# A two-layer attention and gated-MLP kernel: in layer 1's gate pass, the down projection of a block's first half is issued one chunk later

### What does this kernel compute?

```python
def _L1_ffn_ref(x, w_gate, w_up, w_down):            # x: 4 x 1024 x 256, hidden width 1024
    h = silu(x @ w_gate) * (x @ w_up)
    h_sparse = _sparsify_2to4(h)                     # of each 4 neighbours keep the 2 largest by magnitude
    return h_sparse @ w_down

x = L0_attn_x
...                                                  # layer 0
xn = _layernorm(x)
s = _L1_attn_ref(xn, L1_attn_W_attn, L1_attn_b_attn, L1_attn_W_proj, L1_attn_b_proj)
g = _silu(_L1_ffn_ref(xn, L1_ffn_w_gate, L1_ffn_w_up, L1_ffn_w_down))
x = x + s * g
```

### Which lines change?

In layer 1, the down projection of the first half of the block before stands behind chunk ("h", 1, 0) instead of ("h", 0, 3), so behind the first hidden chunk of the next half. The second half's place, ("h", 1, 3), is as before, and layer 0 keeps both of its places.

```diff
     passes = [(0, 0), (0, 1)] + ([(1, 0)] if sparse else [])
-    TURN_AFTER, DOWN_AFTER = ("h", 1, 1), [("h", half, NCH - 1 if sparse else NCH - 2) for half in range(2)]
+    TURN_AFTER, DOWN_AFTER = ("h", 1, 1), [("h", 1, 0), ("h", 1, 3)] if sparse else [("h", half, 1) for half in range(2)]
```

### What did one profiled run look like?

One profiled execution on the slowest core, in us unless ns is written; L12 is line 12 of the kernel. 1 busy time (PEld: TensorE's weight loads), 2 busy tenths in 40 slices (PEclk: granted clock), 3 DMA queues, 4 the chain that ended last, 5 costly groups with the idle time before them and its releaser, 6 DMA issues.

```text
span 1612.7 us, 52082 instructions
## 1 busy us (share of the span) xinstructions
PE 1491.4 (92%) x22426; PEld 966.3 (60%) x22426; DVE 1257.1 (78%) x1923; ACT 940.6 (58%) x1354; POOL 482.4 (30%) x647
## 2 busy tenths in 40 slices
PE   3999998999999999887999999985899999999996
PEld 3877775555555555446888888874455555555543
DVE  6665646898988988827888888886699898898861
ACT  4654453776776766673444444430477677676674
POOL 2454541235334344341000000000133433433434
PEclk9999998999999999999999999997799999999999
DMA  3468712433514425013122112235542451442401
GB/s 114 128 166 185 191 67 68 109 72 103 127 48 130 102 64 173 3 56 123 34 80 79 61 66 80 76 72 106 82 124 58 105 127 44 127 105 60 105 4 53
DMA packets 119973, 148.21 MB, mean 92 GB/s; under 512 B 10720, under 2 KB 92768, under 8 KB 119392
## 3 DMA queue, kind: packets, MB, share of 16 engines
q1 hardware_dynamic: 119744, 144.88, 34.6%
HBM read 93.19 MB, written 50.86 MB: 89 GB/s over the span
## 4 chain that ended last, share of the span: by engine, by line
PE 79%; DVE 12%; issue 3%; DMA 2%; ACT 2%; POOL 1%; SPq 0%; POOLq 0%; DVEq 0%; ACTq 0%
PE ps L1486 15%; PE ps L1528 14%; PE ps L1550 14%; PE ps L807 13%; PE ps L844 10%; DVE max_in L1378 5%; PE ps L818 4%; PE ps L1490 3%; PE ps L1464 3%; PE ps L829 2%; ACT a_probs L1350 1%; PE ps L1454 1%; PE ps L776 1%; DVE f_hT L477 1%; DVE f_beats L692 1%
## 5 line engine op out<-in xcount | busy, mean ns | idle before, releaser
L1378 DVE TENSOR_REDUCE max_in<-ps 128x2 f32<-128x1024 f32 (+3 forms) x768 | 702.6, 948 | 136.7 <-PE ps L1486 81.8
L1350 ACT ACTIVATE a_probs<-ps 128x1024 f32<-128x1024 f32 (+3 forms) x768 | 599.9, 809 | 268.7 <-PE ps L1528 265.8
L1486 PE MATMUL ps<-a_stack 96*32 96x512 bf16 (+5 forms) x5736 | 423.5, 331 | 30.4 <-DVE max_in L1378 18.8
L1528 PE MATMUL ps<-a_stack 99*32 99x512 bf16 (+3 forms) x6144 | 389.1, 330 | 10.0 <-DMA a_stack<-maxT 3.8
L1550 PE MATMUL ps<-a_probs,a_v 128*17 128x512 f32 (+3 forms) x3072 | 321.9, 492 | 2.7 <-ACT a_probs L1350 0.9
L1486 PEld LDWEIGHTS ps<-a_stack 96*32 96x32 bf16 (+1 forms) x5736 | 162.3, 97 | 236.7 <-issue 94.8
L807 PE MATMUL ps<-f_xT,f_up 128*128 128x512 f32 (+1 forms) x1152 | 289.8, 403 | 12.2 <-DVE f_xT L637 4.4
L1283 POOL TENSOR_SCALAR_AFFINE_SELECT a_probs<-a_probs 128x512 f32<-128x512 f32 x256 | 166.4, 650 | 379.1 <-ACT a_probs L1350 379.1
L807 PEld LDWEIGHTS ps<-f_xT,f_up 128*128 128x128 f32 (+1 forms) x1152 | 213.9, 189 | 67.6 <-DVE f_hid L656 6.7
L1490 PE MATMUL ps<-causal,ident_b 128*32 128x128 bf16 (+1 forms) x3820 | 216.0, 221 | 0.0
L1528 PEld LDWEIGHTS ps<-a_stack 99*32 99x32 bf16 x6144 | 134.6, 97 | 121.5 <-DVE max_in L1378 33.9
(11 more groups left out here) (99 smaller groups left out, 1315.3 us busy)
## 6 DMA issues: line engine op xcount, KB each, us to landing
a_stack<-qk_parts SPq DMA_DIRECT2D x384, 128.0 KB
qk_parts<-f_parts SPq DMA_DIRECT2D x32, 768.0 KB, 5.9
values<-f_v_out SPq DMA_DIRECT2D x16, 544.0 KB, 4.3
a_v<-values SPq DMA_DIRECT2D x64, 136.0 KB, 2.8
gate<-f_g_out SPq DMA_DIRECT2D x16, 512.0 KB, 3.0
a_g_in<-gate SPq DMA_DIRECT2D x32, 256.0 KB, 3.8
f_x_in<-in_x SPq DMA_DIRECT2D x8, 512.0 KB, 4.9
a_x_old<-in_x SPq DMA_DIRECT2D x16, 256.0 KB, 2.9
```

The lines of the kernel that those rows point to most:

```text
L1350: nc.scalar.activation(probs[:, at:at + 2, 0:w], pair_at(("E", no), w), ACT.Exp).then_inc(exp_done, 1)
L1378: nc.vector.tensor_reduce(max_in[:, gn % 2, piece, 2 * p:2 * p + 2, i], pair_at(("M", no), w), AX.X, ALU.max).then_inc(max_taken, 1)
L1486: ins = nc.tensor.matmul(out[c:c + strip], q_stack[g][0:PRODUCTS, head, i * P + c:i * P + c + strip], k_stack[g][0:PRODUCTS, head, piece * ...
L1528: ins = nc.tensor.matmul(out[c:c + VW], k_stack[g][0:PRODUCTS + MAXROWS, head, j * P + c:j * P + c + VW], q_stack[g][0:PRODUCTS + MAXROWS, ...
```

### How fast was the old version?

| | us |
|---|---|
| time, median of 3 runs | 1622.4 (1620.88 to 1622.73) |
| the profiled execution: its time | 1614.49 |
| the profiled execution: its span | 1612.7 |
| TensorE busy (matmul) over the span | 1491.4 (92%) |
| VectorE busy | 1257.1 (78%) |
| ScalarE busy | 940.6 (58%) |
| GpSimd busy | 482.4 (30%) |
| from 850 to 1060 us (inside layer 1's gate pass): TensorE | 203.89 of 210 |
| the same stretch: VectorE | 181.64 of 210 |
| the same stretch: ScalarE | 95.59 of 210 |

### What happened to the run time?

New time over old: 0.9936, so faster.

| | before | after |
|---|---|---|
| time, median of 4 executions each | 1621.64 (1619.47 to 1622.73) | 1610.41 (1609.38 to 1612.2) |
| ratio | | 0.9936, 95% interval 0.992 to 0.9952 |
| span of the profiled execution | 1612.7 | 1608.5 |
| its mean granted TensorE clock | 0.975 | 0.975 |

The two traces differ by 4.2 us only.

What follows compares the result with a forecast made beforehand. TensorE was taken to set the pace in layer 1's gate pass; replacing a 1.53 us wait with 0.75 saves 0.78 us in six blocks, 4.7 us, so 1622.4 - 4.7 = 1617.7 us, range 1615.0 to 1621.3.

Steps and rivals of the forecast that it cites:

- What bounds and what moves: Layer 1's gate pass: TensorE sets the pace; its 1.53 us idle before the down projection gives way to about 0.7 us.
- The sum: Layer 1's gate pass: 1.53 - 0.75 = 0.78 us gained per block, six times, 4.7 us.
- Six blocks, block 7 not: Layer 1's gate pass: six of eight blocks have the idle and gain; block 7 has none, should neither gain nor lose.
- VectorE keeps up: Behind this stretch VectorE still waits 0.88 us for the next qk chunk, so it can follow the earlier TensorE.
- The sum carried to the end, 1622.4 - 4.7: After the gate pass: later layers only shift, so the whole 4.7 us reaches the end, giving 1617.7 us.

### Why the prediction had the right mechanism and missed the time

**What bounds and what moves: right.** The forecast said that TensorE idles 1.53 us ahead of the down projection because VectorE's low part (the low half of the split hidden values) isn't ready. With the projection one chunk later, TensorE would run half of the next chunk meanwhile, and a new wait of about 0.7 us, for VectorE's third hidden product to empty its bank, would take the old one's place. The trace shows a wait of 0.74 to 0.76 us with that releaser, and blocks 44.07 us apart for 44.85. When the product was made to come earlier by moving one low part behind it, the wait fell to 0.36 us and the block to 43.70 us, so this product does set it. The sum put the new wait at 0.75 us, where the rows that it went by give 964.29 - 963.6 = 0.69. TensorE goes on 0.06 us after the product's end (956.16, then 956.22), which the forecast doesn't name and which makes up the difference.

**Six blocks, block 7 not: right.** With the new place in block 7 alone the gate pass took as long as before (322.51 for 322.58 us) and the time did not move (ratio 0.9994, 0.9975 to 1.0012). With it in blocks 1 to 6 alone the ratio was 0.9959 (0.9936 to 0.9982).

**VectorE keeps up: right, but with nothing to spare at that place.** The idle of 0.88 us that VectorE had behind this stretch was gone after the change; from 775 to 1060 us TensorE had no waits but the six for the product.

**The sum carried to the end, 1622.4 - 4.7: this step failed, in its base and in what stands outside the gate pass.** The stretch of the gate pass that the change can touch, from the second chunk of block 1 to the first down projection after the last block, got 322.58 - 317.89 = 4.7 us shorter, the forecast sum (4.3 and 4.5 us in two other traces with the six blocks changed). The forecast then let all later work only shift, so it took the rest of the kernel for fixed, and three times of 1620.88 to 1622.73 for its base and its scatter. The rest is not fixed: in eight traces, among them two of the same kernel before, it took 1290.0 to 1294.6 us in no relation to the change. It tends to be longer where TensorE's mean granted clock was lower, and the stretches with a lower clock, 0.80 to 0.96 of 2.4 GHz in the mean, are those around the handovers between passes and at the end, where TensorE idles. Seventy executions of the unchanged kernel, on two chips whose means agree within 0.3 us, took 1610.7 to 1628.8 us, mean 1619.0. So the base of 1622.4 was 3.4 us too high, and a range of 6.3 us was too narrow for medians of a few executions.

**The main cause of the measured outcome.** The change shortens TensorE's waiting by 0.76 to 0.83 us in each of six blocks: from 9.2 to 4.5 us in all, and the stretch by 4.3 to 4.7 us. This is shown, by the traces. With 12 executions of the changed kernel beside 23 of the kernel before, the ratio was 0.9963 (0.9943 to 0.9983), 6 us, and 4.7 us lie inside.

What lies beyond that in the first 11.2 us is put down to the comparison of four executions with four; this is argued, not shown. The four of before (mean 1621.4 us) lay 2.4 us above the mean of the seventy, and the four of after (1610.6) 2.3 us below the 12 later ones of the same changed kernel (1612.9). It is not a common draw: where two sets of four are drawn at random from the seventy times and one is made 4.5 us shorter, their medians lie 11.2 us or more apart in about 3 of 100 cases. Nor is the scatter fully explained. Over the seventy executions the time falls as the mean granted clock rises, with a correlation of -0.71, so the clock goes with about half of the variance. The clock of the first four of before was not recorded.

A straight line through 130 executions of six kernels (the seventy, and 12 each of five changed ones), with one slope for the mean granted clock (1.24 us more for each 0.001 less), gives the change 5.6 us with a standard error of 0.9, blocks 1 to 6 alone 5.5, and block 7 alone 0.4. It gives blocks 1 to 3 4.6 us with the same error, where the trace has 2.3, so that such a fit is no better than about 2 us. Whether a us of the change lies outside the waits stays open.

The sign that was there to be read: the profiled execution of the kernel before had taken 1614.49 us, 6 us less than the fastest of the three times beside it. A forecast with that in view would have taken a base of 1614 to 1623 us, and so, less 4.7 us, a range from about 1610 to 1618 us.

The Trainium skill's page "TensorE: Matmul & The Clock Gate", in its part "The HAM clock gate", says that the window in which the gate looks at TensorE's activity is free-running and isn't reset when a kernel starts, so that the same kernel shows different numbers of slow matmuls from run to run. The traces agree that the clock differs for the same code: the stretch from 1560 us to the end had a granted clock of 0.93 in one execution of the kernel before and 0.85 in another. That such a window is the reason, no run here shows.

### What carries over to other kernels?

When an engine that works in a fixed order waits for an operand, look at what stands next in its order and doesn't need that operand. If that work is put ahead of the wait, as much of it as can run fills the old wait, here half a chunk; then the next buffer may not be free yet, and a new wait begins. Read the gain as the old wait less the new one, and read the result the same way, as the distance of two fixed instants in the trace around the change; that was good to some tenths of a us here, where whole times of the same kernel scatter by 18 us. Before a range is given, compare the profiled execution's own time with the timed ones: a gap larger than the effect warns that the comparison may err by more than the mechanism.

### What did the runs show of the hardware that was not expected?

The scatter of one unchanged kernel on one core, 1610.7 to 1628.8 us in 70 executions (1.1%), was the surprise: its width of 18 us is nearly four times the forecast gain, with mean granted clocks between 0.966 and 0.977. In the traces the clock was 0.99 to 1.00 in the middle of the passes (770 to 1060 and 1170 to 1560 us), where TensorE works nearly without a gap, and 0.80 to 0.96 around the handovers and at the end, where it idles, as in the 12.5 us ahead of the first down projection after the last block: the 48 matmuls behind that idle took 7.5 to 8.6 us, and 5.9 to 6.0 us in the blocks before it. An operation of VectorE that waits for the one just ahead of it started 0.13 us after that one's end; without that wait, 0.09 us before it.
